# Cosine head with keys on partitions, four turned buffers in the Euclidean head, stacked unit matrices

**Profile.** One profiled execution on the slowest core, in us unless ns is written; L12 is line 12 of the kernel. 1 busy time (PEld: TensorE's weight loads), 2 busy tenths in 40 slices (PEclk: granted clock), 3 DMA queues, 4 the chain that ended last, 5 costly groups with the idle time before them and its releaser, 6 DMA issues. The chain is left out here.

```text
span 14772.3 us, 294038 instructions
## 1 busy us (share of the span) xinstructions
PE 13767.2 (93%) x102400; PEld 12275.1 (83%) x102400; DVE 12111.0 (82%) x15424; ACT 11536.1 (78%) x13749; POOL 8180.1 (55%) x5750
## 2 busy tenths in 40 slices
PE   8999659999999999999999999999999978898699
PEld 6878449999999999999999999998888867787466
DVE  3444669999999999999999999998888889676444
ACT  3323349999999999999999999999777778898122
POOL 0000359999999999999999999997000000000100
PEclk9999779999999999999999999999999999999799
DMA  2010441332223313313322222232000045000300
GB/s 99 16 33 15 123 123 42 104 91 84 69 85 93 89 55 101 105 34 109 95 76 73 87 90 73 73 97 77 20 19 19 25 168 213 24 24 19 107 30 24
DMA packets 1109574, 1072.39 MB, mean 73 GB/s; under 512 B 133216, under 2 KB 986400, under 8 KB 1100400
## 3 DMA queue, kind: packets, MB, share of 16 engines
q1 hardware_dynamic: 1023056, 760.95, 16.9%
q0 software_dynamic: 54176, 178.83, 4.0%
q10 hardware_dynamic: 31744, 125.83, 2.6%
HBM read 677.04 MB, written 388.43 MB: 72 GB/s over the span
## 5 line engine op out<-in xcount | busy, mean ns | idle before, releaser
L1573 ACT ACTIVATE distances_diff<-distances_aq,distances_aks 128x1024 f32<-128x1024 f32 x7680 | 8028.8, 1240 | 243.6 <-PE distances_d_ps L1530 126.5
L1530 PE MATMUL distances_d_ps<-ident,distances_diff 128*128 128x128 f32 x61440 | 7238.9, 276 | 225.5 <-DVE distances_d L1644 96.0
L1530 PEld LDWEIGHTS distances_d_ps<-ident,distances_diff 128*128 128x128 f32 x61440 | 6720.6, 142 | 677.5 <-ACT distances_diff L1573 435.0
L1477 POOL TENSOR_TENSOR distances_p_acc<-distances_p_acc,distances_p_max 128x1024 f32<-128x1024 f32 x2048 | 4900.1, 2393 | 49.0 <-POOL distances_p_acc L1477 0.9
L1609 DVE SCALAR_TENSOR_TENSOR distances_m_ps<-distances_fq,distances_dks,distances_m_ps 128x1024 f32<-128x1024 f32 x2560 | 3282.0, 1282 | 11.2 <-DMA distances_fq<-rows 8.6
L1609 DVE SCALAR_TENSOR_TENSOR distances_m_ps<-distances_bq,distances_dks,distances_m_ps 128x1024 f32<-128x1024 f32 x2560 | 3280.5, 1281 | 9.7 <-DMA distances_bq<-rows 7.3
L1472 POOL TENSOR_SCALAR distances_p_max<-distances_pq,distances_pks 128x1024 f32<-128x1024 f32 x2048 | 2291.0, 1125 | 0.0
L873 DVE TENSOR_TENSOR l_t<-l_t_ps,l_t 128x512 fp32r<-128x512 f32 x1024 | 690.5, 687 | 345.8 <-ACT l_t L926 342.8
L399 PE MATMUL attend_o_ps<-attend_v,attend_t 128*128 128x256 f32 x4096 | 957.4, 379 | 0.0
L926 ACT CAST products_t<-products_t_ps 128x512 fp32r<-128x512 f32 x1024 | 595.9, 583 | 441.3 <-PE products_t_ps L775 369.3
L705 POOL DMA_DIRECT2D attended<-l_o x64 | 45.6, 713 | 1610.4 <-DVE l_o L895 1563.8
(11 more groups left out here) (191 smaller groups left out, 17508.8 us busy)
## 6 DMA issues: line engine op xcount, KB each, us to landing
dist<-distances_d SPq DMA_DIRECT2D x512, 512.0 KB, 3.7
distances_d<-dist SPq DMA_DIRECT2D x256, 512.0 KB, 5.0
l_s<-dist SPq DMA_DIRECT2D x32, 4096.0 KB, 12.2
distances_aq<-rows ACTq DMA_DIRECT2D x48, 2048.0 KB, 13.5
distances_fq<-rows SPq DMA_DIRECT2D x32, 1536.0 KB, 13.0
distances_bq<-rows SPq DMA_DIRECT2D x32, 1536.0 KB, 14.9
distances_pq<-rows POOLq DMA_DIRECT2D x16, 2560.0 KB, 19.9
parts<-project_sT POOLq DMA_DIRECT2D x64, 576.0 KB, 4.4
```

Of the source, the lines that this page charges most:

```text
L1477: pool.tensor_tensor(p_acc[:, u, :], p_acc[:, u, :], p_max[:, n % 3, :], ALU.add).then_inc(sum_done, 1)
L1530: mm = pe.matmul(d_ps[:, par, t * P:(t + 1) * P], src[:, t * P:(t + 1) * P], ident[:, :], is_transpose=True, start=start and t * P % BANK ...
L1573: act.activation(diff[:, (N_SCALAR * t + n) % TURN, :], aq_sb[:, n, :], ACT.Abs, bias=aks_sb[:, half, t, n:n + 1], scale=0.5).then_inc(abs ...
```

**Timings so far.**

| what | before |
|---|---|
| median time | 14776.42 us |
| profiled execution, its time | 14773.8 us |
| its span | 14772.3 us |
| mean granted clock | 0.969 |
| busy PE / DVE / ACT / POOL | 93% / 82% / 78% / 55% |
| stores of products | first 10375.4 us, last 11917.5 us |
| stores of l1 and l2 | first 11991.8 us, last 13639.6 us |
| 10800 to 11000 us (products): PE, DVE, ACT busy | 194.10, 164.49, 144.26 us of 200 |
| 12800 to 13000 us (l2): PE, DVE, ACT busy | 187.18, 140.75, 192.32 us of 200 |

**Computes.**

```python
def _sdp(q, k, v):
    logits = jnp.einsum('bne,bme->bnm', q, k) / jnp.sqrt(jnp.asarray(E, q.dtype))
    return jnp.einsum('bnm,bme->bne', jax.nn.softmax(logits, axis=-1), v)
def _cosine(q, k, v):
    qn = q / jnp.linalg.norm(q, axis=-1, keepdims=True)
    kn = k / jnp.linalg.norm(k, axis=-1, keepdims=True)
    logits = jnp.einsum('bne,bme->bnm', qn, kn)
    return jnp.einsum('bnm,bme->bne', jax.nn.softmax(logits, axis=-1), v)
def _l1(q, k, v):
    d = jnp.sum(jnp.abs(q[:, :, None, :] - k[:, None, :, :]), axis=-1)
    return jnp.einsum('bnm,bme->bne', jax.nn.softmax(-d, axis=-1), v)
def _l2(q, k, v):
    d = jnp.sqrt(jnp.sum(jnp.square(q[:, :, None, :] - k[:, None, :, :]), axis=-1))
    return jnp.einsum('bnm,bme->bne', jax.nn.softmax(-d, axis=-1), v)
...
    t = t + _L1_attn_ref(_ln_t(t), L1_attn_Wq, ...)
    t = t + _L1_ffn_ref(_ln_t(t), L1_ffn_router_w, ...)
```

**Patch.**

- The cosine head leaves products and gets a stage of its own, cosine. One unit of it is 128 keys, on partitions, by 1024 queries: scores by four matmuls of 512 columns, exponential from PSUM without a shift, high by ScalarE, low by VectorE, sums over keys by adding on VectorE, four matmuls with v. Nothing is turned but the output, of 1024 queries at once. There are 256 units in 8 groups; a group's output is copied three units into the next group.
- In l2 there are four buffers for turned weights instead of two; of a pair's 16 high copies VectorE makes 4. The norms of the keys are held as 8 rows of 512 for each half, picked by matrices of zeros and ones.
- In all three kinds the output is turned by one matmul with two stacked 64x64 unit matrices instead of two with halves of the unit matrix.

```diff
+            dve.tensor_tensor(ident2[:, :], ident[:, 0:E], ident[:, E:2 * E], ALU.add)
...
-    TB = 2 if l2 else 4
+    TB = 4
+    BY_VECTOR = (3, 7, 11, 15) if l2 else ()
+    BY_SCALAR = [c for c in range(UNITS) if c not in BY_VECTOR]
+    BANKS = N // BANK
...
-            ones = a.sb("ones", [P, P], F32R)
-            kn_sb = a.sb("kn", [P, N], F32R)
+            ones = a.sb("ones", [P, BANKS, P], F32R)
+            kn_sb = a.sb("kn", [P, BANK], F32R)
...
+            def load_norms(u):
+                sp.wait_ge(s_ready, PIECES * (PAIRS * u + 2))
+                for row in range(2):
+                    sp.dma_start(kn_sb.bitcast(F32)[row * BANKS:(row + 1) * BANKS, :],
+                                 norm_rows[row, bass.ds(u * N, N)].rearrange("(b c) -> b c", c=BANK)
+                                 ).then_inc(kn_in, 16)
...
+                            if l2 and c == 1:
+                                load_norms(u)
...
                         if l2:
-                            mm = pe.matmul(s_ps[:, t, w:w + BANK], ones[:, :], kn_sb[:, at],
+                            mm = pe.matmul(s_ps[:, t, w:w + BANK], ones[:, at.start // BANK, :], kn_sb[:, :],
                                            start=False, stop=True)
...
                     for t in range(2):
-                        for half in range(2):
-                            mm = pe.matmul(o_ps[:, r % 2, O_AT + t * E:O_AT + (t + 1) * E],
-                                           oT_sb[:, t * P:(t + 1) * P], ident[:, half * E:(half + 1) * E],
-                                           start=half == 0, stop=half == 1)
+                        mm = pe.matmul(o_ps[:, r % 2, O_AT + t * E:O_AT + (t + 1) * E],
+                                       oT_sb[:, t * P:(t + 1) * P], ident2[:, :], start=True, stop=True)
                     mm.then_inc(o_turned, 1)
...
-                    dve.wait_ge(high_ready, UNITS * (R * k + r) + c + 1)
+                    g = R * k + r
+                    if c in BY_VECTOR:
+                        dve.wait_ge(t_ready, R * UNITS + UNITS * g + c + 1)
+                        dve.wait_ge(pv_done, UNITS * g + c + 1)
+                        dve.tensor_copy(t_sb[:, c % TB, 0, :], t_ps[:, c % 2, :]).then_inc(high_here, 1)
+                        dve.wait_ge(high_here, len(BY_VECTOR) * g + BY_VECTOR.index(c) + 1)
+                    else:
+                        dve.wait_ge(high_ready, len(BY_SCALAR) * g + BY_SCALAR.index(c) + 1)
                     dve.tensor_tensor(t_sb[:, c % TB, 1, :], t_ps[:, c % 2, :], t_sb.bitcast(F32)[:, c % TB, 0, :],
                                       ALU.subtract).then_inc(low_ready, 1)
...
-                    if old:
+                    if old and c in BY_SCALAR:
                         make_high(c)
...
+def cosine(nc, qT, kT, v, ident2, out):
+    QW = 2 * BANK
+    QB = QW // P
+    GROUPS = TOKENS // QW
+    HALF = GROUPS // B
+    SLOTS = 3
+    RING = 4
+    AFTER = 6
+    CHUNK = 8
+    CHUNKS = TILES // CHUNK
...
+        s_ps = a.ps("s_ps", [P, SLOTS, QW])
+        o_ps = a.ps("o_ps", [P, QW])
...
+        def slot_of(y):
+            g, t = divmod(y, TILES)
+            return y + max(g - 1, 0) + (1 if g and t >= AFTER else 0)
+        def end_slot(g):
+            return slot_of(TILES * (g + 1) + AFTER - 1) + 1 if g + 1 < GROUPS else slot_of(UNITS - 1) + 1
+        unit_in = {slot_of(y): y for y in range(UNITS)}
+        end_in = {end_slot(g): g for g in range(GROUPS)}
+        ALL = UNITS + GROUPS
...
+        def _(pe):
+            def scores(y, slot):
+                g, t = divmod(y, TILES)
+                if t == 0:
+                    pe.wait_ge(q_in[g % 2], 16 * (g // 2 + 1))
+                if t % CHUNK == 0:
+                    pe.wait_ge(k_in[t // CHUNK], 16 * len(k_sb) * (g // HALF + 1))
+                for w in range(0, QW, BANK):
+                    for n, sb in enumerate(k_sb):
+                        mm = pe.matmul(s_ps[:, slot, w:w + BANK], sb[:, t * P:(t + 1) * P], q_sb[:, g % 2, w:w + BANK],
+                                       start=n == 0, stop=n == len(k_sb) - 1)
+                mm.then_inc(s_ready, 1)
+            def times_v(y):
+                g, t = divmod(y, TILES)
+                if t == 0 and g:
+                    pe.wait_ge(o_copied, g)
+                if t % CHUNK == 0:
+                    pe.wait_ge(v_in[t // CHUNK], 16 * (g // HALF + 1))
+                pe.wait_ge(low_ready, y + 1)
+                for which, part in enumerate((high, low)):
+                    for w in range(0, QW, BANK):
+                        mm = pe.matmul(o_ps[:, w:w + BANK], v_sb[:, t, :], part[:, y % RING, w:w + BANK],
+                                       start=t == 0 and which == 0, stop=t == TILES - 1 and which == 1)
+                mm.then_inc(pv_done, 1)
+            def end(g, slot):
+                pe.wait_ge(o_copied, g + 1)
+                pe.wait_ge(sum_done, TILES * (g + 1))
+                for b in range(QB):
+                    at = slice(b * P, (b + 1) * P)
+                    pe.matmul(s_ps[:, slot, b * P:b * P + E], oT_sb[:, at], ident2[:, :], start=True, stop=True)
+                    mm = pe.matmul(s_ps[:, slot, b * P + E:b * P + E + 1], sums[:, g % 2, at], ones[:, :],
+                                   start=True, stop=True)
+                mm.then_inc(o_turned, 1)
+            pe.wait_ge(ones_ready, 1)
+            for x in range(ALL + SLOTS):
+                free = x - SLOTS
+                if x < ALL and free in unit_in:
+                    pe.wait_ge(exp_done, unit_in[free] + 1)
+                elif x < ALL and free in end_in:
+                    pe.wait_ge(o_done, end_in[free] + 1)
+                if x in unit_in:
+                    scores(unit_in[x], x % SLOTS)
+                elif x in end_in and x < ALL - 1:
+                    end(end_in[x], x % SLOTS)
+                if free in unit_in:
+                    times_v(unit_in[free])
+            end(GROUPS - 1, (ALL - 1) % SLOTS)
+        @block.scalar
+        def _(act):
+            def exponentiate(y):
+                act.wait_ge(s_ready, y + 1)
+                if y >= RING:
+                    act.wait_ge(low_ready, y - RING + 1)
+                act.activation(e_sb[:, y % RING, :], s_ps[:, slot_of(y) % SLOTS, :], ACT.Exp).then_inc(exp_done, 1)
+            def make_high(y):
+                act.wait_ge(exp_done, y + 1)
+                if y >= RING:
+                    act.wait_ge(pv_done, y - RING + 1)
+                act.copy(high[:, y % RING, :], e_sb[:, y % RING, :]).then_inc(high_ready, 1)
+            for y in range(UNITS + 1):
+                if y < UNITS:
+                    exponentiate(y)
+                if y:
+                    make_high(y - 1)
+        @block.vector
+        def _(dve):
+            dve.memset(ones[:, :], 1.0).then_inc(ones_ready, 1)
+            def make_low(y):
+                dve.wait_ge(high_ready, y + 1)
+                if y >= RING:
+                    dve.wait_ge(pv_done, y - RING + 1)
+                dve.tensor_tensor(low[:, y % RING, :], e_sb[:, y % RING, :],
+                                  high.bitcast(F32)[:, y % RING, :], ALU.subtract).then_inc(low_ready, 1)
+            def add(y):
+                g, t = divmod(y, TILES)
+                to = sums[:, g % 2, :]
+                dve.wait_ge(exp_done, y + 1)
+                if t == 0:
+                    if g >= 2:
+                        dve.wait_ge(o_turned, g - 1)
+                    dve.tensor_copy(to, e_sb[:, y % RING, :]).then_inc(sum_done, 1)
+                else:
+                    dve.wait_ge(sum_done, y)
+                    dve.tensor_tensor(to, e_sb[:, y % RING, :], to, ALU.add).then_inc(sum_done, 1)
+            def take_output(g):
+                dve.wait_ge(pv_done, TILES * (g + 1))
+                if g:
+                    dve.wait_ge(o_turned, g)
+                dve.tensor_copy(oT_sb[:, :], o_ps[:, :]).then_inc(o_copied, 1)
+            def finish(g):
+                s = s_ps[:, end_slot(g) % SLOTS, :].rearrange("p (b c) -> p b c", c=P)
+                dve.wait_ge(o_turned, g + 1)
+                if g >= 2:
+                    dve.wait_ge(stored[g % 2], 16 * (g // 2))
+                dve.reciprocal(recip[:, g % 2, :].unsqueeze(2), s[:, :, E:E + 1]).then_inc(recip_ready, 1)
+                dve.wait_ge(recip_ready, g + 1)
+                dve.tensor_tensor(o_sb[:, g % 2, :, :], s[:, :, 0:E],
+                                  recip[:, g % 2, :].unsqueeze(2).broadcast_to([P, QB, E]), ALU.mult
+                                  ).then_inc(o_done, 1)
+            for y in range(UNITS + 1):
+                g, t = divmod(y, TILES)
+                if g and t == SLOTS:
+                    take_output(g - 1)
+                if y:
+                    make_low(y - 1)
+                if y < UNITS:
+                    add(y)
+                if 1 <= g < GROUPS and t == AFTER:
+                    finish(g - 1)
```

(132 more changed lines are left out.)

**Effect.** Change in run time: -1.1%.

With the change the kernel takes 14617.85 us (median of 4 runs, 14612.06 to 14623.1) against 14775.56 us before (median of 4, 14773.81 to 14777.5): a ratio of 0.9893, 95% interval 0.9877 to 0.9909, or 158 us less. It lies in the forecast range, 18 us above the forecast.

What follows compares the result with a forecast made beforehand. VectorE was taken to bound the new cosine stage, TensorE the dot head, ScalarE l2; savings of 113 + 16 + 48 = 177 us from 14776 us gave 14600 us, range 14555 to 14665 us.

Steps and rivals of the forecast that it cites:

- Cosine stage: Cosine head's new stage: VectorE bounds it, about 670 us against 783 us in products, 113 us saved.
- The old half: Cosine head's half of products before the change: 32 pairs at 24.48 us each, 783 us.
- A unit: New cosine stage: two VectorE passes of 128x1024 cost 2.43 us a unit, 622 us for 256.
- The ends of groups of 32 units: New cosine stage: eight outputs, each copied, reciprocal taken and multiplied, add 17 us.
- three slots for scores and four buffers for weights cover the latencies: New cosine stage: rings of three and four units suffice, as VectorE needs only what others finish one or two units ahead.
- Dot head: Dot head: bound by TensorE, so halving the turning back saves 0.5 us a pair, 16 us over 32 pairs.
- Euclidean head (the stage l2): l2: ScalarE bounds; four casts fewer and less turning back take a pair from 29.9 to 28.4 us, 48 us saved.
- No change in the L1 head: L1 head: nothing was expected to change.
- The slower side: Cosine stage: exponential, cast, remainder, v in lockstep, 901 us plus 47, giving 14877 us; chance of slower 0.03.

**Why the total was right, and which steps were not.**

The main cause of the 158 us is the cosine head's own stage with keys on partitions: put alone into the kernel before, it made 117 us of them (14659.5 us; 112 us in the trace). It needs no turning of weights and no copy of scores, and VectorE bounds its steady stretch at 2.27 us for a unit of 128 keys by 1024 queries: with VectorE's adding cut to 64 of 1024 columns the kernel fell by a further 109 us, to 14508.5 us. The rest is in the Euclidean head, 43.7 us in the trace, with about 2.5 us in the dot head and 1.0 us in the L1 head. Forecast were 177 us against 158 measured; most of what is missing is the dot head.

- **Cosine stage, 113 us forecast, 110 in the trace of the changed kernel: right in size, by three errors that cancelled, which is luck.** The old half was priced at 783 us from a mean of 24.48 us a pair that held the drained end; steady pairs lie 24.8 us apart, 794 us. A unit was priced at 2.43 us, the sum of two reported durations; passes of 1.22 us start 1.13 to 1.14 us apart, so 256 units take 581 us and not 622. These two made the saving 11 and 41 us too small. The ends of groups of 32 units were priced at 17 us for eight, VectorE's work alone. But stores lie 83.5 us apart where 32 units make 72.6, so seven boundaries cost 7 x 10.9 = 76 us, 59 us more. The step that failed is that three slots for scores and four buffers for weights cover the latencies: they do in a steady stretch, not where the single output buffer must be emptied. TensorE waits 4.17 us for the copy, during which its granted clock falls to 0.50, and runs at that for 4.4 us more. With VectorE's copy of a group's output one unit earlier the seven waits took 13.2 us in all and not 29.2, about 25 us and not 51 ran at the low clock, and the kernel took 14585.2 us, 33 us less. An end of a group still cost 7.0 us in that run, and what sets these was not tested.
- **Dot head, 16 us forecast: wrong.** It was called bound by TensorE, which was busy 194.1 of 200 us, and 0.5 us a pair was to be saved. In the trace its busy time fell by only 4.1 us in 20 pairs, 0.2 us a pair, and this became waiting for the remainder that VectorE makes, 9.4 us before and 13.6 after in 500 us. With the output turned back in halves everywhere, as before the change, the dot head took 748.6 instead of 746.1 us. Busy time with modelled tails did not show a bound; putting the work back showed that there was little of one. What does set the 24.8 us a pair was not tested.
- **Euclidean head (the stage l2), 48 us forecast, 43.7 measured: the size was right, the mechanism half right.** The step was that ScalarE, idle only 31 us in 900, bounds, so that four casts fewer carry the gain. With the casts moved but two buffers for turned weights, l2 took 1002.6 us against 1007.5 before, and these 4.9 us are what the shorter turning back is worth (5.1 us, from the run that put it back in halves): moving the casts gained nothing alone. With four buffers and all casts on ScalarE it took 983.0 us, so the buffers are worth about 19 us. With both it took 963.8 us: once the buffers are there, the casts are worth another 19.2 us. ScalarE's waits before the change had said it: 24.0 of those 31 us were for the product with v to free a buffer. The steady pair came to 28.6 us where 28.4 was forecast.
- **No change in the L1 head: right**, within 1.0 us.
- **The slower side**, a lockstep of exponential, cast, remainder and product at 3.5 us a unit, did not come: VectorE had no gap in steady stretches.

**What to carry to other kernels.**

Price a pass from start to start, not by its reported duration, and a stage's period from steady intervals, not from first to last. Where an accumulator in PSUM has one buffer, count what its emptying makes the other engines wait, with the clock that TensorE loses in it, and copy early: here one unit sooner was worth 33 us. Moving work off the busiest engine gains only if its inputs and buffers let it run ahead: look at what ends even its small waits. Two changes can then be worth more together than each alone, as buffers and casts were here.

**What the runs showed of the hardware.**

- TensorE waited 4.17 us after steady work at a granted clock of 1.00. The clock fell to 0.50 some 2 us before the wait ended and stayed there for 4.4 us of work. With VectorE's copy one unit earlier the wait was 1.90 us; the clock was still 1.00 when work began again, fell to 0.50 about 0.8 us later and stayed there for about 3 us. At another end of a group in that run the wait was 1.87 us and the clock did not fall. The Trainium skill, TensorE: Matmul & The Clock Gate, section What's actually happening, describes a clock gate with two levels, 1.2 GHz cold and 2.4 GHz warm. The trace agrees: the granted clock in these stretches stood at 0.50 or 1.00, and four matmuls of 512 columns took 1.91 us at the one level and 1.07 at the other.
- With casts on VectorE every fourth pair of l2 took about 1.6 us longer (29.8 against 28.2 us with four buffers, 30.9 against 29.4 with two), but less than 0.1 us longer with all casts on ScalarE. Four pairs are one turn of the loop. In one of these VectorE's remainder began at 12722.69 us, 1.9 us after the cast it is put down to had ended at 12720.79. The queue q14, which the profile calls instruction, moved 3.69 MB, against 3.15 MB with all casts on ScalarE. Whether loading VectorE's longer loop is the cause was not tried.
